# Layer two of a graph network before an expert layer: VectorE's split of the next sum moved into the normalisation chain, and the early expert picked over three tiles

### What does this kernel compute?

```python
# x: (3125, 256); h starts as the normalised x
for W, b, g, be in ((W1, b1, ln_g1, ln_b1), (W2, b2, ln_g2, ln_b2)):
    h_res = h
    xw = h @ W
    agg = segment_sum(norm[:, None] * xw[row], col) + (dis * dis)[:, None] * xw
    h = relu(layernorm(safe(agg + b), g, be))      # safe: not-a-number becomes 0
    h = safe(h + h_res)
x1 = x + h
x2 = layernorm(x1)
topk_vals, topk_idx = top_k(x2 @ gate_w + gate_b, 2)   # 16 experts
y = x2 + sum(softmax(topk_vals) * expert[topk_idx](x2))
out = x1 + layernorm(y) * gamma + beta
```

### Which lines change?

Four things change, and nothing is computed otherwise.

1. The split of the next sum leaves `choose` and goes into `finish_tile`, at one of three places. SPLIT_SOON (steps 29, 30, 31): `take_rest` right behind line 1018, `take_low` behind line 1021. SPLIT_MID (32, 33): `take_rest` behind line 1021, `take_low` behind line 1033. SPLIT_LATE (28 and 34 to 51): `take_rest` behind line 1033, `take_low` behind line 1039.
2. ScalarE's two copies move likewise into `marks`, ahead of the marker or the root that follows there. The copy for the first early block (`early_xt(act, 0, ...)`) comes behind the last sum's middle copy.
3. LAG_STEPS becomes (14, 11, 8, 5, 2).
4. EARLY_T becomes 18, and the choice of the early expert is cut in three: `popular` with 8 operations in `seat(18)`, `early_rows_of` with 7 in `seat(19)`, `take_popular` with 2 in `seat(20)`. Where TensorE counts the rows for it (line 1537) moves one step ahead, and the early blocks take their rows from 18 tiles.

```diff
-EARLY, EARLY_IN, BY_ACT, EARLY_T = 8, 4, 6, 19
+EARLY, EARLY_IN, BY_ACT, EARLY_T = 8, 4, 6, 18
...
-LAG_STEPS = (13, 11, 8, 6, 3, 1)
+LAG_STEPS = (14, 11, 8, 5, 2)
+SPLIT_SOON, SPLIT_MID, SPLIT_LATE = range(3)
...
+        def split_in_chain(k):
+
+            if not VT + 2 <= k < 2 * VT:
+                return None
+            if k == AHEAD_K or later(k) >= 10:
+                return SPLIT_SOON
+            return SPLIT_MID if later(k) >= 5 else SPLIT_LATE
...
                     link(dve.scalar_tensor_tensor(y, y, small[:, 0, 2:3], shift, ALU.mult, ALU.add))
+                    if split == SPLIT_SOON:
+                        take_rest(k_split)
                     link(dve.scalar_tensor_tensor(y, y, BIG, y, ALU.is_le, ALU.mult))
                     to = z if q else h[:, d, :]
                     dve.scalar_tensor_tensor(to, y, 0.0, h[:, d, :], ALU.max, ALU.add).then_inc(z_made, 1)
+                    if split == SPLIT_SOON:
+                        take_low(k_split)
+                    if split == SPLIT_MID:
+                        take_rest(k_split)
                     dve.wait_ge(z_marked, i + 1)
...
                         dve.bn_aggr(small[:, 1, 0:2], stats[:, 1, :]).then_inc(var_x, 1)
+                        if split == SPLIT_MID:
+                            take_low(k_split)
+                        if split == SPLIT_LATE:
+                            take_rest(k_split)
                         dve.wait_ge(std_x, r + 1)
...
+                        if split == SPLIT_LATE:
+                            take_low(k_split)
                         dve.wait_ge(x2_ready, r + 1)
...
-                    if nxt is not None:
-                        take_rest(nxt)
                     link(dve.tensor_scalar(which[:, :], top_at[:, 0:2], EXPERTS - 1.0, None, ALU.min))
-                    if nxt is not None:
-                        take_low(nxt)
...
                     if r == EARLY_T:
                         popular()
                     if r == EARLY_T + 1:
+                        early_rows_of()
+                    if r == EARLY_T + 2:
                         take_popular()
...
+                        if split == SPLIT_LATE:
+                            out_high(k_split)
                         act.wait_ge(var_x, r + 1)
                         act.activation(small[:, 1, 2:3], small[:, 1, 1:2], ACT.Sqrt, bias=eps[:, 0:1]).then_inc(std_x, 1)
+                        if split == SPLIT_LATE:
+                            out_mid(k_split)
+                        if k_split == 2 * VT - 1:
+                            early_xt(act, 0, early_px)
```

More of the change, by code:

```diff
@@ L450, in loads_of, with later @@
             return sum(place_of(j) == place_of(k) for j in range(k + 1) if not VT <= j < VT + ARING)
+        def later(k):
+            j = k - AHEAD_K - 1
+            return LAG_STEPS[j] if 0 <= j < len(LAG_STEPS) else 0
+        def split_in_chain(k):
[4 more added lines that the diff above has]
+            return SPLIT_MID if later(k) >= 5 else SPLIT_LATE
         def in_parts(k):
@@ L997, in take_low, with finish_tile @@
                     dve.tensor_tensor(ov_parts[:, k % 2, 2, :], ov_rest, ov_parts[:, k % 2, 1, :], ALU.subtract).then_inc(ov_ready, 1)
-                def finish_tile(q, d, i, nxt, r_seat=None):
+                def finish_tile(q, d, i, nxt, r_seat=None, split=None, k_split=None):
                     bias, gain, shift = (vec[3 * q + k] for k in range(3))
@@ L1039, in finish_tile, with choose @@
                         dve.tensor_scalar(x2[:, r % XRING, :], x1s, small[:, 1, 0:1], small[:, 1, 2:3], ALU.subtract, ALU.mult).then_inc(x2_ready, 1)
+                        if split == SPLIT_LATE:
+                            take_low(k_split)
                         dve.wait_ge(x2_ready, r + 1)
-                def choose(r, nxt=None):
+                def choose(r):
                     d = NT - 1 - r
@@ L1109, in _ @@
                     nxt = k + 1 if k + 1 < 2 * VT else None
-                    if not (q == 1 and done_at(1, order(k - 1)[1]) and i - NT >= 2):
+                    if split_in_chain(k) is None:
                         take_rest(k)
@@ L1122, in _ @@
                         if r >= 1:
-                            choose(r - 1, k + 1 if k + 1 < 2 * VT else None)
+                            choose(r - 1)
                         i += 1
@@ L1227, in _, with out_high @@
                             take_product(t - 1)
-                def take_out(k):
+                def out_high(k):
                     act.wait_ge(ov_ps, k + 1)
@@ L1232, in take_out, with out_mid, marks @@
                         act.wait_ge(combined, k - 1)
[L1233 to L1240, removed]
+                    act.activation(ov_parts[:, k % 2, 0, :], ov_bank(k), ACT.Copy).then_inc(ov_high, 1)
+                def out_mid(k):
+                    act.wait_ge(ov_left, k + 1)
+                    act.activation(ov_parts[:, k % 2, 1, :], ov_rest, ACT.Copy).then_inc(ov_mid, 1)
                 early_px, early_py = bank(0, 0, D), bank(4, 0, D)
-                def marks(q, d, i):
+                def marks(q, d, i, split=None, k_split=None):
                     last = i == 2 * NT - 1
@@ L1289, in _ @@
                     q, t = order(k)
-                    take_out(k)
+                    if split_in_chain(k) is None:
+                        out_high(k)
+                        out_mid(k)
                     if 3 <= t < VT and q == 0:
@@ L1299, in _ @@
                     for d in done_at(q, t):
-                        marks(q, d, i)
+                        marks(q, d, i, split_in_chain(k + 1) if q else None, k + 1)
                         i += 1
```

6 lines of the change are left out of this document (2 added, 4 removed).

### What does the profiler show before the change?

The page is one execution under the profiler, slowest core; times in us unless marked ns, Lnnn a source line. Parts: engine busy times, 40 slices in busy tenths (PEclk is TensorE's granted clock), DMA queues, the critical chain, the costliest instruction groups (busy, mean ns, idle before and its releaser), DMA issues. The chain is left out here.

```text
span 1173.9 us, 19637 instructions
## 1 busy us (share of the span) xinstructions
PE 1076.2 (92%) x6397; PEld 932.1 (79%) x6397; DVE 713.3 (61%) x2156; ACT 395.7 (34%) x930; POOL 617.2 (53%) x676
## 2 busy tenths in 40 slices
PE   3787889999999999699999999999998999999964
PEld 2666768888888888588787788888877899999953
DVE  8999991135444444325367777777777655545435
ACT  3758765312222222112222222222213243333365
POOL 5777777777777777771002221221126855555524
PEclk9975558999999999899999999999999999999988
DMA  6999940243443331322075444545457632222255
GB/s 224 311 382 377 361 170 2 80 153 113 134 148 113 118 108 57 113 75 95 8 289 185 156 170 166 167 169 175 148 152 258 190 117 73 73 70 73 73 163 182
DMA packets 81200, 181.56 MB, mean 155 GB/s; under 512 B 29617, under 2 KB 59142, under 8 KB 75078
## 3 DMA queue, kind: packets, MB, share of 16 engines
q1 hardware_dynamic: 49736, 152.34, 36.6%
q0 software_dynamic: 19776, 15.76, 5.4%
q10 hardware_dynamic: 11582, 12.14, 3.3%
HBM read 122.77 MB, written 57.41 MB: 153 GB/s over the span
## 5 line engine op out<-in xcount | busy, mean ns | idle before, releaser
L650 POOL DMA_INDIRECT weights_by_cell<-hidt x391 | 392.0, 1003 | 132.5 <-issue 123.0
L1590 PE MATMUL ps<-x_rows,w 128*128 128x256 f32 x1250 | 284.8, 382 | 9.0 <-DMA w<-weights_by_cell 9.0
L1590 PE MATMUL ps<-w 128*128 128x256 f32 x1164 | 268.9, 383 | 0.0
L1590 PEld LDWEIGHTS ps<-x_rows,w 128*128 128x128 f32 x1250 | 235.6, 192 | 40.6 <-DMA w<-weights_by_cell 9.8
L1590 PEld LDWEIGHTS ps<-w 128*128 128x128 f32 x1164 | 214.6, 191 | 25.7
L716 POOL TENSOR_TENSOR x_rows<-hot,beta_b 128x256 f32<-128x256 f32 x25 | 18.1, 723 | 279.3 <-DVE hot L1030 279.3
L204 POOL DMA_INDIRECT expert_rows_by_token<-yb,ids x58 | 57.6, 994 | 78.0 <-DVE yb L1990 75.5
L1967 DVE TENSOR_SCALAR hidt<-ps,b1t 128x128 f32<-128x128 f32 x200 | 56.3, 344 | 67.4 <-PE ps L1792 67.4
L1805 PE MATMUL ps<-w,hidt 128*128 (+1 forms) x400 | 94.6, 379 | 0.0
L1792 PEld LDWEIGHTS ps<-xt_e,w1s 128*128 128x128 f32 x752 | 91.4, 192 | 2.4
L1792 PE MATMUL ps<-xt_e,w1s 128*128 128x128 f32 x752 | 91.5, 275 | 0.0
(11 more groups left out here) (293 smaller groups left out, 1679.1 us busy)
## 6 DMA issues: line engine op xcount, KB each, us to landing
w<-weights_by_cell SPq DMA_DIRECT2D x46, 1600.0 KB
weights_by_cell<-w SPq DMA_DIRECT2D x26, 1600.0 KB, 8.7
w<-in_L_ffn_w_dram SPq DMA_DIRECT2D x32, 512.0 KB, 10.2
weights_by_cell<-hidt POOLq DMA_INDIRECT x391
normalised_rows<-hot ACTq DMA_DIRECT2D x25, 128.0 KB, 6.3
w<-in_x_dram ACTq DMA_DIRECT2D x1, 3072.0 KB
hot<-in_x_dram ACTq DMA_DIRECT2D x24, 128.0 KB, 7.7
out_dram<-w SPq DMA_DIRECT2D x24, 128.0 KB
```

The costliest lines, as they stand in the source:

```text
L650: pool.indirect_dma_start(adj[:, :], bass.IndirectOffsetOnAxis(ap=cell[0:m, c:c + 1].bitcast(U32), axis=0), w_cell[0:m, n, half * CH + j:h ...
L1590: mm = pe.matmul(ov_bank(k), ring[:, place_of(k), s * P:(s + 1) * P], tab[q][:, s, :], start=(s == 0), stop=(s == NT - 1))
```

### How fast was the old version?

| | us |
|---|---|
| median of 3 runs | 1179.08 |
| lowest, highest | 1175.92, 1179.27 |
| the profiled execution, its own time | 1175.62 |
| its span, first to last instruction | 1173.9 |

### Did it help?

| | before | after |
|---|---|---|
| median | 1179.17 us (6 runs, 1175.92 to 1185.66) | 1167.77 us (6 runs, 1167.22 to 1174.07) |
| the profiled execution, its own time | 1175.62 | 1171.13 |
| its span | 1173.9 | 1169.2 |
| layer two, first own product to first early turn | 305.25 | 293.73 |

A forecast was written before the change was run, and what follows sets the result against it. TensorE carries layer two but waits for the next sum's split, which VectorE reaches late, closing a circle. 6.1 + 1.3 + 4.2 - 0.6 = 11.0 us off the median 1179.08 gives 1168.1 us, range 1163.5 to 1173 (0.70).

The forecast's parts named there:

- Step 28 to 34: Layer two's first steps: with the split in the chain, combine 34 comes at 671.5 for 677.68, gaining 6.1 us.
- SOON circle: Loop from bank read through `x2`, turn and combine to the next read: 11.04 us plus 0.4 for the halves, 11.44.
- 34 to 47: Combines 34 to 47 of layer two: thirteen steps of 12.57 us instead of 12.67, 1.3 us more gained.
- the rival on the sum: LATE chains ask before the sum is ready, delaying root, `x2` and turn in some 17 steps; 1183 us, chance 0.04.
- The choice: Combines 47 to 50: choosing the early expert in pieces ends TensorE's waits and its lower clock, gaining 4.2 us.
- part 2: The early expert chosen in three tiles, each piece below the 1.4 us room opened by moving the split: 4.2 us.
- each piece below the room: Choice pieces of 1.27 and 1.12 us fit the 1.4 us opened per step, so TensorE doesn't wait.
- The tail: Behind the last sum: the root queued behind ScalarE's high copy delays `x2` and the turn, 0.6 us lost.
- A longer circle through `x2`: Steps 29 to 34: halves don't fit the waits, 1.5 us more ahead of `x2`; 1173.7 us, chance 0.12.
- The choice too long: The 1.27 us piece overshoots, TensorE idles and loses its clock; 1170.6 to 1172.3 us, chance 0.07.
- Slower because the chain waits for the sum: LATE steps: a late sum delays root, `x2` and turn; at 2.3 us, 15 lost and 1183 us; chance 0.04.
- Given back: Behind the layer, a transfer or queue that doesn't move with it eats the gain; 1176 to 1179 us, chance 0.07.

The follow-up runs named there:

- the last comparison: Changed kernel run again beside the changed kernel with all splits LATE and the last split behind `x2`, six runs each: 1169.09 us against 1168.23 us.

### Why was the prediction right, point by point?

**Step 28 to 34.** On the clock of before, the combines came at 602.18, 614.20, 625.62, 637.04, 648.48, 659.76 and 671.48; forecast were 602.3, 614.3, 625.8, 637.2, 648.5, 659.8 and 671.5. The gain is 6.20 for 6.1. The SOON circle of 11.42 (629.24 to 640.66) is made up as it was reckoned: 1.25 to the bank's read, 9.40 to the end of `x2` (+0.32 for the two halves, taken as +0.4), 0.06, and 0.71 from the turn. Two sizes were off there and cancel, 0.71 for 0.65 and 0.32 for 0.40. At combine 31 the read comes 1.61 behind it, not 1.25, so that the first MID step took 11.44 though its chain (9.06) got no longer. It stood in the trace of before too, where combine 31 starts at 639.32 and VectorE reads at 640.92; I had taken the pair of the next step. The turn of step 29 waited 0.16, not 0.5.

**34 to 47.** 13 steps in 163.55 us (675.10 to 838.65), 12.58 each, instead of 164.68: 1.13 for 1.3. The LATE places are 19 (step 28 and 34 to 51), not 18 as the rival on the sum has it; nothing hangs on it.

**The choice.** Combines 47 to 50: 37.77 us (838.65 to 876.42) instead of 41.96, so 4.19 for 4.2. The size was right, but my heading gave it to part 2. The runs divide it: of the 4.19 the split alone takes 3.30 (its combines 47 to 50 are 38.66 apart), because the room it opens covers all but 0.9 of the 2.39 us; and cutting the choice adds 0.89. Within the 3.30 lie 1.31 us of the clock, which the profiled execution of the kernel before lost, and the kernels with the choice alone and with the lags alone did not (40.67 and 40.66 from combine 47 to 50, for 41.96). To that extent the 4.2 were met because this one execution had lost its clock there; that the change saves these 1.31 us each time isn't shown. The bound "each piece below the room" was right: 1.27 and 1.12 against 1.49. VectorE in the two pieces (of `seat(18)` and of `seat(19)`, beside the earlier trace rows):

```profile
841.69 0.17 DVE L1089 TENSOR_TENSOR early_score<-ps,may_early 128x16 f32<-128x16 f32 x1
...
842.96 0.17 DVE L1121 TENSOR_TENSOR rank<-ps,base 128x16 f32<-128x16 f32 x1
...
854.30 0.15 DVE L1099 SCALAR_TENSOR_TENSOR early_rows<-early_lead,early_top 128x1 f32<-128x1 f32 x1
...
855.42 0.17 DVE L1121 TENSOR_TENSOR rank<-ps,base 128x16 f32<-128x16 f32 x1
```

**The tail.** The turn came 1.71 us behind the layer's end (885.00 to 886.71) for 1.08: 0.63 lost for 0.6, with the wait of 1.33 for "about 1.3". The cause named is 0.43 of it, which is what the kernel with the last split behind `x2` takes back. The other 0.2 is that the chain itself comes later against the sum: line 1033 ended 0.04 us behind the layer's end, line 1052 ends 0.25 behind it, with either order. ScalarE's high copy, then its root, then VectorE's `take_rest` and `x2`:

```profile
885.20 0.38 ACT L1258 ACTIVATE layer<-ps 128x256 bf16<-128x256 f32 x1 [1.56 <-PE ps L1623]
885.48 0.29 ACT L1296 ACTIVATE small<-small,eps 128x1 f32<-128x1 f32 x1
```

```profile
885.62 0.42 DVE L1004 TENSOR_TENSOR layer<-ps,layer 128x256 f32<-128x256 f32 x1 [0.36 <-ACT layer L1258]
885.96 0.15 DVE L1058 RECIPROCAL small<-small 128x1 f32<-128x1 f32 x1
886.14 0.51 DVE L1062 TENSOR_SCALAR hot<-hot,small 128x256 f32<-128x256 f32 x1
```

The root stands behind the copy and did not pass it. Step 28 shows it best: line 1052 ends at 603.14 and gives the root its input, the copy still waits for the sum until 603.25, and the root starts at 603.53. The Trainium skill ("TensorE: Matmul & The Clock Gate", the table that opens the page) lists ScalarE's queue as a strict FIFO, and the trace agrees. At `tail_root_first`, the kernel with the last split behind `x2`, the root ran 0.04 us after its input.

The whole tail took 0.88 more (41.00 for 40.12). Behind the turn the loss first grows: the first products of the third early block start 11.80 us behind the layer's end, where they started 10.68 behind it. Before and after:

```profile
903.58 2.94 PE L238 MATMUL ps<-xt_e,w1e 128*128 128x128 f32 x16 [2.55 <-ACT xt_e L212]
```

```profile
896.80 3.68 PE L239 MATMUL ps<-xt_e,w1e 128*128 128x128 f32 x16 [3.09 <-ACT xt_e L213]
```

They wait for a copy of ScalarE that stands behind its marker, and the marker for VectorE's chain, which takes 5.65 us from the bank's read to line 1036 instead of 5.11 to line 1021. Two of its operations run long beside GpSimd (the last section); I hadn't looked at that in the prediction. Of the 1.12 us 0.24 come back in the rest of the tail. The other kernels with this order took 41.0 too, but for the one with every split at the LATE place, 39.7: its wait is the same 3.09, but the clock of its tail is 1.00 and not 0.96, and these 16 products take 2.05 us and not 3.68.

**The rivals.** A longer circle through `x2`: no, it was 11.4 at most. The choice too long: no, by 0.2 us; whole, it would have been (0.9 in the kernel with the split alone), though without the clock's fall. Slower because the chain waits for the sum: the mechanism is real, since at the SOON place it costs the layer 61 us, and even LATE shows its edge (0.18 ahead of `take_rest` in a plain step). What kept it away is the place, as worked out: 8.9 us behind the combine against about 9.4; in the step shown the high copy starts 9.10 us behind combine 43 (788.33 to 797.43), and VectorE is ready for it at 9.34. Given back: no; the experts' blocks took 200.1 us for 199.8, and in the final stage and layer one only scatter was found.

**The sum.** 6.20 + 1.13 + 4.19 is 11.52 in the layer; less the tail's 0.63 to 0.88 it is 10.6 to 10.9. The medians say 11.4 beside each other and 10.5 in the last comparison. The 11.0 lie between. How much of the medians' difference is the clock's 1.31 us, one profiled execution can't say.

### What carries over to other kernels?

Write a dependence that goes round several engines as a circle, from row to row, and set it against the busiest engine's own work per step; the larger of the two is the step, and the difference is a room in which other work is free up to its size and costs full price beyond. Work that has to go into an in-order queue belongs into a wait that already stands there, and never ahead of the moment at which its input is made: a few microseconds too early cost five times what the whole change brought. Cutting a long piece pays only where each step has such a room (0.89 us here); without it the waits are cut up as well, and their sum stays.

### What did the runs show of the hardware that I had not expected?

**The clock after idle time is not a fixed toll.** Idle times of 0.67 and 1.41 us ahead of combine 49 were followed by products at the lower clock in the kernel before (1.80 for nine), and by none in the kernel with the lags alone (1.14 for nine, the same two idle times), a difference of 1.31 us. With 1.92 us ahead of each turn ten of 16 steps came out 1.3 to 1.7 us longer than the shortest, as slow products and not as waits.

**Small operations of VectorE follow each other at different distances.** Twelve linked memsets of one column took 1.49 us, about 0.12 from start to start, and one lasts 0.059. I had taken 0.2, the distance of the choice's linked operations, which last 0.14 to 0.18 each. A delay is to be measured in its own trace before an expectation rests on it.

**VectorE beside GpSimd.** In the tail two operations of VectorE are stretched: the cast of `slot_id` and the masked copy, usually 0.17 and 0.45 us. VectorE, then GpSimd at the same time:

```profile
891.10 0.77 DVE L1126 CAST slot_id<-which 128x2 int32<-128x2 f32 x1
891.90 0.92 DVE L1024 COPY_PREDICATED layer<-mark_a,zeros 128x256 f32<-128x256 int32 x1
```

```profile
891.73 1.65 POOL L196 TENSOR_TENSOR xb<-xb,zeros 128x256 f32<-128x256 f32 x2
```

The copy lies wholly beside GpSimd's two operations and takes 0.47 more; the cast reaches only 0.14 us into them and takes 0.60 more. All five executions profiled with this order show it (0.75 to 0.77 and 0.92 to 0.93). With the last split behind `x2` VectorE comes 1.4 us earlier, ahead of GpSimd: both take their usual time, and another operation of the chain is stretched instead, 1.37 for the usual 0.49:

```profile
889.68 0.17 DVE L1128 CAST slot_id<-which 128x2 int32<-128x2 f32 x1
889.88 0.45 DVE L1024 COPY_PREDICATED layer<-mark_a,zeros 128x256 f32<-128x256 int32 x1
891.05 1.37 DVE L1028 SCALAR_TENSOR_TENSOR layer<-layer,small,vec 128x256 f32<-128x256 f32 x1
```

```profile
890.71 1.42 POOL L196 TENSOR_TENSOR xb<-xb,zeros 128x256 f32<-128x256 f32 x2
```

The Trainium skill ("GPSIMD Engine Reference", the specifications) has the two engines share their interfaces to SBUF and names contention for instructions of VectorE that have two SBUF inputs or run in a two-port mode. The masked copy and line 1028 have two inputs and agree with it. The cast has one, and whether it runs in such a mode no run here shows.
